# First loads, patch buffers and zero products at the head of a vision transformer layer

## What was changed

Tile 0 and the convolution weights are loaded in two halves each, and the first convolution waits for the first half before its products 0 to 2 and for the second half before its products 3 to 5. Patch tiles have four buffers, the two new ones being `HT`, and tiles 2 and 3 are asked for ahead of the steps. TensorE multiplies zeros five times ahead of step 0 and twice more ahead of the first transposition. The eight loads of the Q, K and V weights are asked for on ScalarE's queue, once the first halves have landed.

```diff
--- before.py
+++ after.py
@@ -181,7 +181,8 @@
             assert marks[0] <= ARENA_COLS, marks
             return ARENA[:, a:a + n]
 
-        PT = [cut(KC * P) for _ in range(2)]
+
+        PT = [cut(KC * P) for _ in range(2)] + [h[:, :] for h in HT]
         CW = cut(KC * D)
         WQKV = [cut(3 * D) for _ in range(2)]
         XN = [cut(D) for _ in range(2)]
@@ -249,12 +250,12 @@
         consts_in = sem("consts_in")
         pos_in = [sem(f"pos_in{i}") for i in range(3)]
         gains_in = sem("gains_in")
-        conv_w_in = sem("conv_w_in")
+        first_in = [sem(f"first_in{i}") for i in range(2)]
         qkv_w_in = sem("qkv_w_in")
         mixer_w_in = sem("mixer_w_in")
         common_w_in = sem("common_w_in")
         expert_w_in = sem("expert_w_in")
-        patch_in = [sem(f"patch_in{i}") for i in range(2)]
+        patch_in = [sem(f"patch_in{i}") for i in range(len(PT))]
         gains_ready = sem("gains_ready")
         set_up = sem("set_up")
         cleared = sem("cleared")
@@ -340,23 +341,24 @@
                 t0, t1 = ROW_PARTS[part]
                 sp.dma_start(H[:, t0 * D:t1 * D], pos[:, t0 * D:t1 * D]).then_inc(pos_in[part], 16)
 
-            sp.dma_start(PT[0], patches[0]).then_inc(patch_in[0], 16)
-            sp.dma_start(CW, conv_w).then_inc(conv_w_in, 16)
+
+            for g in range(2):
+                part = slice(g * KC // 2 * P, (g + 1) * KC // 2 * P)
+                sp.dma_start(PT[0][:, part], patches[0][:, part]).then_inc(first_in[g], 16)
+                part = slice(g * KC // 2 * D, (g + 1) * KC // 2 * D)
+                sp.dma_start(CW[:, part], conv_w[:, part]).then_inc(first_in[g], 16)
             sp.dma_start(CB[:], conv_b).then_inc(pos_in[0], 16)
             load_rows(0)
             sp.dma_start(PT[1], patches[1]).then_inc(patch_in[1], 16)
             sp.dma_start(CST[:], consts).then_inc(consts_in, 16)
-            for rows, n in ((slice(0, P), P), (slice(P, D + 1), DB + 1)):
-                w = WQKV[rows.start // P][0:n]
-                sp.dma_start(w[:, 0:D], w_qkv[rows, 0:D]).then_inc(qkv_w_in, 16)
-                sp.dma_start(w[:, D:D + P], w_qkv[rows, D + DB:2 * D]).then_inc(qkv_w_in, 16)
-                sp.dma_start(w[:, D + P:2 * D], w_qkv[rows, D:D + DB]).then_inc(qkv_w_in, 16)
-                sp.dma_start(w[:, 2 * D:3 * D], w_qkv[rows, 2 * D:3 * D]).then_inc(qkv_w_in, 16)
+            sp.dma_start(PT[2], patches[2]).then_inc(patch_in[2], 16)
             load_rows(1)
+            sp.dma_start(PT[3], patches[3]).then_inc(patch_in[3], 16)
 
             def load_patch(t):
-                sp.wait_ge(conv_done, t - 1)
-                sp.dma_start(PT[t % 2], patches[t]).then_inc(patch_in[t % 2], 16)
+                slot = t % len(PT)
+                sp.wait_ge(conv_done, t - len(PT) + 1)
+                sp.dma_start(PT[slot], patches[t]).then_inc(patch_in[slot], 16)
 
             def store_v(t):
                 sp.wait_ge(v_copied, t + 1)
@@ -406,8 +408,8 @@
                     load_gains()
                 if s == 6:
                     load_mixer()
-                if 2 <= s < TILES:
-                    load_patch(s)
+                if len(PT) <= s + 2 < TILES:
+                    load_patch(s + 2)
                 kv, k2, ke = at_step(s, PROJECT_AT + 2, TILES), at_step(s, SPREAD_AT + 2, FOURS), at_step(s, 9, EXPERTS)
                 if kv is not None:
                     store_v(kv)
@@ -468,17 +470,24 @@
             ident = const("ident")
 
             def conv(t):
-                if t == 0:
-                    pe.wait_ge(conv_w_in, 16)
-                pe.wait_ge(patch_in[t % 2], 16 * (t // 2 + 1))
+                slot = t % len(PT)
+                if t >= 1:
+                    pe.wait_ge(patch_in[slot], 16 * (t // len(PT) + (slot > 0)))
                 if t >= 1:
                     pe.wait_ge(h_added, t)
                 if placed_before(WO_PLACE, t):
                     pe.wait_ge(h2_added, placed_before(WO_PLACE, t))
                 for c in range(KC):
-                    last = pe.matmul(conv_bank[:, 0:D], PT[t % 2][:, c * P:c * P + P], CW[:, c * D:c * D + D],
+                    if t == 0 and c % (KC // 2) == 0:
+                        pe.wait_ge(first_in[c // (KC // 2)], 32)
+                    last = pe.matmul(conv_bank[:, 0:D], PT[slot][:, c * P:c * P + P], CW[:, c * D:c * D + D],
                                      start=c == 0, stop=c == KC - 1)
                 last.then_inc(conv_done, 1)
+
+            def multiply_zeros(times):
+
+                for _ in range(times):
+                    pe.matmul(turn_bank[:, 0:D], ZERO[:, 0:P], ZERO[:, 0:D], start=True, stop=True)
 
             def transpose_tile(src, dst):
                 pe.transpose(dst[:, 0:P], src[:, 0:P], ident)
@@ -657,6 +666,8 @@
                 if ky is not None:
                     transpose_xn2(ky)
 
+            pe.wait_ge(zeroed, 2)
+            multiply_zeros(5)
             for s in range(LATE_AT):
                 kc, kx, kp, kq = (at_step(s, a, TILES) for a in (0, XT_AT, PROJECT_AT, QKT_AT))
                 ks, kv = at_step(s, SCORE_AT, FOURS), at_step(s, WEIGH_AT, FOURS)
@@ -668,6 +679,8 @@
                     common_down(kd)
                 if kr is not None:
                     route(kr)
+                if kx == 0:
+                    multiply_zeros(2)
                 if kx is not None:
                     transpose_xn(kx)
                 if kp is not None:
@@ -785,6 +798,13 @@
                                               bias=b1[:, bias:bias + 1])
                     last.then_inc(gelu_done, 1)
 
+            act.wait_ge(first_in[0], 32)
+            for rows, n in ((slice(0, P), P), (slice(P, D + 1), DB + 1)):
+                w = WQKV[rows.start // P][0:n]
+                act.dma_start(w[:, 0:D], w_qkv[rows, 0:D]).then_inc(qkv_w_in, 16)
+                act.dma_start(w[:, D:D + P], w_qkv[rows, D + DB:2 * D]).then_inc(qkv_w_in, 16)
+                act.dma_start(w[:, D + P:2 * D], w_qkv[rows, D:D + DB]).then_inc(qkv_w_in, 16)
+                act.dma_start(w[:, 2 * D:3 * D], w_qkv[rows, 2 * D:3 * D]).then_inc(qkv_w_in, 16)
             for s in range(STEPS):
                 kx, kp, kq = (at_step(s, a, TILES) for a in (XT_AT, PROJECT_AT, QKT_AT))
                 ks, kv = at_step(s, SCORE_AT, FOURS), at_step(s, WEIGH_AT, FOURS)
```

## What the kernel has to compute

```python
def reference(x, ...):
    h = tok(x, conv_w, conv_b, pos_table)   # patches * conv_w + conv_b + pos_emb
    h = h + attn(_layernorm(h), Wq, Wk, bk, Wv, bv, gq, gk, Wo, bo)
    h = h + ffn(_layernorm(h), Ws, bs, W1, b1, W2, b2)
    return h

# attn: q = layernorm(x @ Wq.T) * gq; k = layernorm(x @ Wk.T + bk) * gk
#       v = x @ Wv.T + bv; 12 heads of 16; softmax over the queries (axis=-2)
#       o @ Wo.T + bo + x
# ffn:  9 experts, gelu between W1 and W2, expert 0 common to all tokens,
#       mixed with the expert of the highest routing probability
```

## Baseline

| what | value |
|---|---|
| median of 3 runs | 371.99 us |
| lowest and highest | 369.39, 372.47 us |
| the profiled execution's own time | 370.74 us |
| its span in the trace | 368.9 us |
| TensorE busy in the span | 348.1 us (94%) |
| VectorE, ScalarE, GpSimd busy | 171.6, 159.2, 175.0 us |
| TensorE waits in the first 50 us, the largest | 5.3 us, for the convolution weights |

### One profiled run, no edit

One profiled execution on the slowest core, in us unless ns is written; L12 is line 12 of the kernel. 1 busy time (PEld: TensorE's weight loads), 2 busy tenths in 40 slices (PEclk: granted clock), 3 DMA queues, 4 the chain that ended last, 5 costly groups with the idle time before them and its releaser, 6 DMA issues.

```text
span 368.9 us, 9462 instructions
## 1 busy us (share of the span) xinstructions
PE 348.1 (94%) x3275; PEld 322.1 (87%) x3275; DVE 171.6 (47%) x517; ACT 159.2 (43%) x507; POOL 175.0 (47%) x234
## 2 busy tenths in 40 slices
PE   4889999999999999998889999999999999999992
PEld 4678798899999999988879999999999999999991
DVE  3566778888888864654423475212121111111121
ACT  1122232333333357576634533445754444555430
POOL 1567797977776765343121037700133333333334
PEclk9999999999999999999989999999999999999997
DMA  8825476899655311101000018751877767677310
GB/s 269 280 91 149 137 224 180 262 211 292 176 174 175 135 48 49 36 16 38 0 2 0 3 37 272 227 117 48 231 202 182 171 162 196 156 175 169 77 19 0
DMA packets 39591, 49.70 MB, mean 135 GB/s; under 512 B 9788, under 2 KB 31305, under 8 KB 39545
## 3 DMA queue, kind: packets, MB, share of 16 engines
q1 hardware_dynamic: 34521, 43.39, 40.2%
q0 software_dynamic: 5024, 5.72, 8.4%
HBM read 39.84 MB, written 10.27 MB: 136 GB/s over the span
## 4 chain that ended last, share of the span: by engine, by line
PE 87%; DMA 3%; ACT 3%; DVE 2%; issue 1%; SPq 1%; POOL 1%; POOLq 1%; DVEq 0%
PE up_banks L592 12%; PE conv_bank L479 9%; PE up_banks L600 7%; PE score_banks L609 7%; PE conv_bank L609 7%; PE score_banks L542 7%; PE qk_bank L609 6%; PE score_banks L592 4%; PE vo_bank L558 4%; PE turn_bank L484 2%; DMA ARENA<-in_patches 2%; PE score_banks L600 2%; PE turn_bank L502 2%; PE qk_bank L520 2%; PE qk_bank L521 2%; PE conv_bank L570 1%
## 5 line engine op out<-in xcount | busy, mean ns | idle before, releaser
L1241 POOL DMA_INDIRECT out<-ARENA,SLOT_ROWS x25 | 38.6, 1546 | 85.8 <-DVE ARENA L1140 54.2
L479 PE MATMUL conv_bank<-ARENA 128*128 128x192 f32 x216 | 40.9, 341 | 8.0 <-DMA ARENA<-in_conv_w 5.3
L784 ACT ACTIVATE HT<-up_banks,B1T 128x128 f32<-128x128 f32 x108 | 29.8, 375 | 39.5 <-PE up_banks L600 39.5
L479 PEld LDWEIGHTS conv_bank<-ARENA 128*128 128x128 f32 x216 | 36.4, 198 | 9.5 <-DMA ARENA<-in_conv_w 5.3
L1193 POOL TENSOR_TENSOR ARENA<-ARENA,R 108x768 f32<-108x768 f32 x16 | 23.9, 1495 | 38.5 <-DVE R L915 38.4
L1138 DVE TENSOR_TENSOR ARENA<-conv_bank,B 128x192 f32<-128x192 f32 x13 | 4.6, 358 | 68.8 <-PE conv_bank L609 68.8
L592 PE MATMUL up_banks<-XN2T,W 128*128 128x128 f32 x216 | 28.3, 283 | 3.0 <-DVE QK L961 3.0
L592 PEld LDWEIGHTS up_banks<-XN2T,W 128*128 128x128 f32 x216 | 27.0, 197 | 3.9 <-DVE QK L961 3.9
L609 PE MATMUL score_banks<-W,HT 128*128 128x192 f32 x156 | 28.6, 333 | 0.3 <-issue 0.3
L1181 POOL TENSOR_TENSOR ARENA<-QK,GM 128x432 f32<-128x432 f32 x32 | 28.8, 921 | 0.0
L1231 POOL DMA_INDIRECT packed_tokens<-XN,SLOT x18 | 17.8, 991 | 22.0 <-DVE SLOT L1044 16.8
(11 more groups left out here) (168 smaller groups left out, 783.3 us busy)
## 6 DMA issues: line engine op xcount, KB each, us to landing
ARENA<-in_w SPq DMA_DIRECT2D x25, 384.0 KB, 3.2
ARENA<-in_patches SPq DMA_DIRECT2D x18, 384.0 KB, 3.3
ARENA<-v_rows SPq DMA_DIRECT2D x48, 108.0 KB
W<-in_w SPq DMA_DIRECT2D x9, 576.0 KB, 6.1
ARENA<-in_w_rest SPq DMA_DIRECT2D x50, 96.0 KB, 3.7
packed_tokens<-ZERO POOLq DMA_DIRECT2D x1, 2425.0 KB, 16.3
ARENA<-packed_tokens SPq DMA_DIRECT2D x25, 97.0 KB, 3.5
v_rows<-ARENA SPq DMA_DIRECT2D x18, 96.0 KB, 2.1
```

The lines of the kernel that those rows point to most:

```text
L479: last = pe.matmul(conv_bank[:, 0:D], PT[t % 2][:, c * P:c * P + P], CW[:, c * D:c * D + D], start=c == 0, stop=c == KC - 1)
L784: last = act.activation(h[:, to:to + P], half(banks, g)[:, c * P:c * P + P], ACT.Gelu, bias=b1[:, bias:bias + 1])
L1241: pool.indirect_dma_start(out, bass.IndirectOffsetOnAxis(ap=SLOT_ROWS[:, 2 * n + 1:2 * n + 2].bitcast(I32), axis=0), YR[n % RING], None, b ...
```

## Expected

TensorE was taken as the bound from the middle of the run on. Head gains of 1.3 + 0.2 + 1.0 + 0.5 = 3.0 us, 2.7 of them lasting, gave 369.3 us, range 366.8 to 371.8.

## On the chip

Slower: a run takes 0.85% more time than it did.

The change made the kernel slower: 373.54 us median of 20 runs (370.63 to 375.42) against 370.41 us (367.49 to 374.60) before. The ratio is 1.0085, with a 95% interval of 1.0061 to 1.0108. The profiled execution took 373.37 us.

The account below looks back on a forecast made before the run.

Parts of the forecast that it names:

- The zeros and the halves end the first convolution near 7 us and start the second near 8.9: Head: first convolution ends near 7 instead of 9.55 us; second starts near 8.9 instead of 10.19, a gain of 1.3 us.
- the foreseen 8.1 to 8.6: Head: end in us of GpSimd's bias addition, with positional rows asked for two issues later, the same bytes ahead.
- The zero products ahead of the first transposition cost 0.3 us and eat most of a 0.47 us wait: Ahead of the first transposition: two zero products cost some 0.3 us of the third convolution's 0.47 us patch wait; gain 0.2.
- the sum: Gains of 1.3 + 0.2 + 1.0 + 0.5 = 3.0 us, of which 2.7 should last.
- The late patches of 1.07 and 0.52 us vanish: Fourth convolution and 33.83 us: four buffers let patches 2 and 3 be asked for early, gaining 1.0 and 0.5 us.
- strongest way to a slower kernel: Head: positional rows slip by 2 us, TensorE idles, two convolutions run at half speed, 2.0 us more each; about 375 us.
- the 1% that had a chance of 0.67: Whole kernel: time within 1% of before, chance 0.67; faster by over 1% had 0.28, slower by over 1% 0.05.
- What the head gives reaches the end nearly whole: From mid-run TensorE is the bound, waiting at most 3.0 us for VectorE after 50 us; 2.7 of 3.0 us should last.

Follow-up runs that it names:

- the fastest variant: The changed kernel with GpSimd's bias additions one step later and the Q, K and V weight loads back on SyncE's queue: 368.46 us, ratio 0.9926 to before.

## Afterwards

### Why the prediction was wrong

The prediction was 369.3 us, a gain of 2.7 on the 371.99 us then known for the kernel before, with a range of 366.8 to 371.8. The measured time was 373.54 us against 370.41 before, a loss of 3.1 us, beyond the range.

**Main cause.** After the third convolution TensorE had 0.44 us of work between 13.88 and 18.21 us. Its clock then fell to 0.50 (1.2 GHz) for 6.8 us, just when the first projection and the fourth convolution ran: that work took 7.3 us (18.21 to 25.54), against 4.2 us of work before and 3.9 us (15.33 to 19.23) in the fastest variant tried, at full clock. With zero products put into that gap and nothing else changed, the clock stayed at 1.00 and the kernel took 370.74 us, 2.8 less. Over all runs the mean granted clock was 0.989 before, 0.981 after and 0.989 with the gap filled. The idle time had two causes, one behind the other: GpSimd's wait for positional rows 2 to 7 stands ahead of the inverse root that tile 1 needs, and the Q, K and V weights, asked for on a second queue, landed only at 17.5 us. Moving only the weights' loads back to SyncE's queue gave 372.38 us, and moving only GpSimd's bias additions, with their wait, one step later gave 375.33 us. Neither can be told from the kernel after by its interval, and in both traces the clock still fell. Doing both gave 368.46 us, 0.74% below the kernel before, with the clock at 1.00 in the head.

Point by point:

- *The zeros and the halves end the first convolution near 7 us and start the second near 8.9.* Right: 7.55 and 8.87 us. The bias addition that the second convolution depends on ended at 8.16 us, inside the foreseen 8.1 to 8.6. What the zeros are worth by themselves was not measured.
- *The zero products ahead of the first transposition cost 0.3 us and eat most of a 0.47 us wait.* Right in the sum and not in the price: they took 0.65 us (10.89 to 11.54), the wait was gone, and the third convolution started 1.66 us sooner, against the 1.5 that the sum had.
- *The late patches of 1.07 and 0.52 us vanish, so the gain grows to 3.0 us.* The waits did vanish, and this is the step that failed. The sum moved every later start by the gain so far and looked only at waits that the trace before shows as long. Tile 1's inverse root could not move: GpSimd waited for positional rows 2 to 7 ahead of it, 0.40 us before and 2.29 after, and the root came 0.56 us later than before. Nor did the weights stay out of the way: they landed at 17.5 us and the first projection started at 18.21 instead of 16.19. The sum held no term for either, though the diff moved the weights' eight loads to another queue and put patch tile 2 ahead of the rows in SyncE's queue. In place of a further 1.5 us gained behind the third convolution, what follows the fourth started 4.1 us later than before.
- *The clock.* The prediction knew that idle time could halve the speed, and put this only into its strongest way to a slower kernel, 375 us, by way of late rows for the first convolutions. The mechanism was right, the place was not. Rows 0 and 1 came in time; rows 2 to 7 and the weights did not. That 375 us lies near the measured 373.54 is luck, as the second convolution started 1.3 us sooner and not 0.3 later. The loss of 0.85% lies within the 1% that had a chance of 0.67, but the range ended at 371.8 us, too low for this head: the rows had no slack, as GpSimd already waited 0.40 us for them, and the weights' slack of 6 us before (last packet at 9.8, projection at 16.19) was used up by the move to the other queue.
- *What the head gives reaches the end nearly whole.* Right from 146 us on, and here it carried a loss: 2.61 us at the common expert's first product and 2.66 at the last product. Ahead of that it was less than whole, as 1.5 of 4.1 us was made up.

The Trainium skill describes the clock in "TensorE: Matmul & The Clock Gate", Part 1: the slow state is the default, and activity releases it. The trace of the kernel after agrees: the granted clock fell to 0.50 at 18.5 us, behind the idle stretch up to 18.21 us, and was 1.00 again from 25.3 us, while TensorE worked.

### What to carry to other kernels

When an early stage is sped up, list what each later stage waits for and when it lands, also the waits that cost nothing yet: a wait of 0.40 us on an engine that isn't the bottleneck became 2.29 us, and it stood in program order ahead of what the bottleneck needed. Be wary of a transfer of small packets that is needed soon on a second queue beside one full of large packets: here it took 10.8 us. In the same queue ahead of the prefetches it was through by 11.2 us in the fastest variant. Full speed bought by zero products at the start is lost again if the first real gap lets the clock fall; check the granted clock of the stretches after the change, and close the gap.

### What the runs showed of the hardware

- Idle times of under 3 us were enough for the clock to fall: with the weights' loads alone moved back to SyncE's queue, TensorE was idle for 0.67 us ahead of the third convolution and for 2.78 us ahead of 17.85 us, and from 19.2 us the clock was at 0.50 for 3.4 us. In the head of the kernel before and of the one with both edits (weights back, bias additions later) the longest idle times past the first convolution were 1.07 and 1.70 us, and the clock held. What exactly makes it fall was not isolated.
- The column of the granted clock reads 1.00 from the start, but in the kernel before the first convolution took 4.21 us and the second 2.19. Ahead of the record's first entry, near 10 us there, the durations tell the clock and the column doesn't.
- Two queues shared the DMA engines by packets and not by bytes: 420 packets with 1.37 MB against 378 with 0.20 MB in the same 4 us. So the weights' 0.45 MB took 10.8 us, while the engines moved 391 GB/s in all from 10 to 14 us.
- The profile's bracket can name the last transfer to land before an instruction although that instruction doesn't wait for it: the transposition of tile 1 at 16.48 us is put down to the weights, and by the code it waits for VectorE.
- A second stretch at 0.50, near 190 us, is in every trace, 3.4 us long in the kernels before and after and 6.8 in the one with zeros in the gap; with the bias additions alone moved there are two, of 3.4 us each. In these two traces the last product came 1.6 us later than the head explains. The spread of single runs (7.1 us before, 4.8 after) is larger than most effects here, so heads were compared by milestones at 143 us and not by spans.
